# One queue for all transfers, and two turned matrices stored and loaded apart, in a graph attention kernel

**Profile.** How to read it: one execution, slowest core, us unless ns; L and a number is a source line. 1 busy time by engine, 2 the same in 40 slices (tenths; PEclk the granted TensorE clock), 3 DMA queues, 4 the chain that set the end, 5 groups by cost and what they waited for, 6 DMA issues and landing times.

```text
span 1211.0 us, 19718 instructions
## 1 busy us (share of the span) xinstructions
PE 1129.0 (93%) x5569; PEld 948.7 (78%) x5569; DVE 908.6 (75%) x1784; ACT 528.5 (44%) x996; POOL 495.3 (41%) x1047
## 2 busy tenths in 40 slices
PE   8999999989999999999999999999999999999993
PEld 7878878877878878788778787887878878777872
DVE  4568777877777878777787777787877788777765
ACT  4333443444443445344445344354434444444444
POOL 1133454334454435354435355443535433435521
PEclk9999999999999999999999999999999999999996
DMA  9242355443456444365543355554446554345323
GB/s 234 47 118 75 78 166 164 142 112 117 127 165 164 142 124 108 123 163 165 152 128 110 119 151 165 156 147 118 105 133 165 165 143 119 124 108 166 131 88 139
DMA packets 141294, 162.41 MB, mean 134 GB/s; under 512 B 13008, under 2 KB 94544, under 8 KB 141264
## 3 DMA queue, kind: packets, MB, share of 16 engines
q1 hardware_dynamic: 77904, 130.58, 36.3%
q10 hardware_dynamic: 63360, 31.46, 11.7%
HBM read 112.00 MB, written 50.00 MB: 134 GB/s over the span
## 4 chain that ended last, share of the span: by engine, by line
PE 42%; DVE 24%; DMA 19%; issue 8%; SPq 4%; POOL 1%; ACT 1%; DVEq 0%; POOLq 0%; ACTq 0%
PE ring L346 27%; DMA turn_dram<-block_turned 9%; DMA whole_turned<-turn_dram 8%; PE gram_ps L380 5%; PE gram_ps L378 5%; PE gram_ps L379 5%; SPq L276 3%; DVE diag L809 3%; DVE m_l L869 2%; DVE t_lo L704 2%; DVE v_lo L704 2%; DVE block_turned L836 2%; DVE d_g L848 2%; DVE wl_raw L890 2%; DVE wg_raw L831 1%
## 5 line engine op out<-in xcount | busy, mean ns | idle before, releaser
L1146 POOL TENSOR_TENSOR xt_lo<-xt_whole,xt_hi 128x512 fp32r<-128x512 f32 x128 | 162.0, 1301 | 382.5 <-ACT xt_hi L530 382.5
L346 PE MATMUL ring<-xt_hi,u_hi 128*128 128x512 f32 x640 | 262.5, 410 | 54.6 <-DVE t_lo L704 51.8
L346 PE MATMUL ring<-xt_lo,u_hi 128*128 128x512 f32 x640 | 256.9, 401 | 0.0
L346 PE MATMUL ring<-xt_hi,u_lo 128*128 128x512 f32 x640 | 256.9, 401 | 0.0
L530 ACT ACTIVATE t_hi<-ring 128x512 fp32r<-128x512 f32 x256 | 150.1, 592 | 172.0 <-PE ring L346 168.0
L530 ACT ACTIVATE v_hi<-ring 128x512 fp32r<-128x512 f32 x128 | 76.5, 598 | 309.4 <-PE ring L367 309.4
L346 PEld LDWEIGHTS ring<-xt_hi,u_hi 128*128 128x128 f32 x640 | 124.7, 195 | 99.3 <-DVE t_lo L704 65.0
L365 PE MATMUL ring<-wvo_hi,xt_hi 128*128 128x512 f32 x512 | 199.8, 390 | 0.0
L366 PE MATMUL ring<-wvo_lo,xt_hi 128*128 128x512 f32 x512 | 199.6, 390 | 0.0
L367 PE MATMUL ring<-wvo_hi,xt_lo 128*128 128x512 f32 x512 | 199.2, 389 | 0.0
L704 DVE TENSOR_TENSOR t_lo<-ring,t_hi 128x512 fp32r<-128x512 f32 x256 | 167.7, 673 | 23.4 <-ACT t_hi L530 22.3
(11 more groups left out here) (150 smaller groups left out, 1873.9 us busy)
## 6 DMA issues: line engine op xcount, KB each, us to landing
x_blocks<-in_x ACTq DMA_DIRECT2D x120, 256.0 KB, 8.0
wo_raw<-in_x SPq DMA_DIRECT2D x64, 256.0 KB, 4.9
wv_raw<-in_x SPq DMA_DIRECT2D x64, 256.0 KB, 5.8
out_y<-wo_raw SPq DMA_DIRECT2D x64, 256.0 KB, 6.9
out_y<-wv_raw SPq DMA_DIRECT2D x64, 256.0 KB, 5.6
turn_dram<-block_turned SPq DMA_DIRECT2D x31, 512.0 KB, 3.2
whole_turned<-turn_dram SPq DMA_DIRECT2D x124, 128.0 KB, 3.0
wl_raw<-coef_dram SPq DMA_DIRECT2D x31, 512.0 KB, 5.3
```

Source lines behind the costliest of these rows:

```text
L346: last = nc.tensor.matmul(out, lhsT, rhs, start=(n == 0), stop=(n == len(pairs) - 1))
L1146: nc.gpsimd.tensor_tensor(xt_lo[parity][:, :, b], xt_whole[b][:], xt_hi[parity][:, :, b].bitcast(F32), ALU.subtract).then_inc(xt_lo_made, 1)
```

**Starting point.**

| | us |
|---|---|
| Median of 3 runs (range) | 1207.08 (1206.85 to 1210.7) |
| The profiled execution's own time | 1212.79 |
| Its span in the profile | 1211.0 |
| TensorE busy | 1129.0 (93%) |
| VectorE busy | 908.6 (75%) |
| ScalarE busy | 528.5 (44%) |
| GpSimd busy | 495.3 (41%) |
| Mean granted TensorE clock | 0.974 |

**Task.**

```python
z_l = einsum('bnd,ed->bne', h, W_lang); z_g = einsum('bnd,ed->bne', h, W_grav)
v = einsum('bnd,ed->bne', h, W_V)
zn = z_l / maximum(norm(z_l), EPS)
A_l = maximum(einsum('bnd,bmd->bnm', zn, zn), 0) * not_eye
d2 = maximum(sq + sq.T - 2 * einsum('bnd,bmd->bnm', z_g, z_g), 0)   # sq: row norms of z_g
A_g = exp(-d2 / (2 * sigma * sigma)) * not_eye
K = w_l * row_stochastic(A_l * mask) + (1 - w_l) * row_stochastic(A_g * mask)
y = layernorm(x + einsum('bnd,ed->bne', K @ v, W_O))
```

**Change tried.** The turned blocks of P and Q get tiles with P and Q apart, a DRAM buffer each and semaphores each; P's are stored and loaded as soon as P is turned. All loads of x blocks are issued by SyncE, in two halves of two graphs. SyncE's order in a group becomes: P and Q turned over, the scales, the first half of the next blocks, the reload of x, the coefficients, the store of y, the second half of the blocks. On VectorE the operations on P come ahead of the third split of v, and the edge operations between the splits of t; on ScalarE the split of K comes ahead of the splits of t and the exponential behind the first of them.

```diff
-        block_turned = sb("block_turned", [P, C, A * GB, Q])
-        whole_turned = sb("whole_turned", [P, C, A * GB, Q])
+        block_turned = sb("block_turned", [P, A, C, GB, Q])
+        whole_turned = sb("whole_turned", [P, A, C, GB, Q])
...
-            def turn_over(g):
-
-                sp.wait_ge(turned_blocks, 3 * (g + 1))
-                sp.dma_start(turn_dram, block_turned[:].rearrange("p j v r -> p j (v r)")).then_inc(turn_stored, 16)
-                sp.wait_ge(turn_stored, 16 * (g + 1))
+            def turn_over(g, m):
+
+                sp.wait_ge(turned_blocks, 3 * g + 2 + m)
+                sp.dma_start(turn_dram[m].rearrange("p j k -> p (j k)"),
+                             block_turned[:, m].rearrange("p j b r -> p (j b r)")).then_inc(turn_stored[m], 16)
+                sp.wait_ge(turn_stored[m], 16 * (g + 1))
                 for j in range(C):
-                    sp.dma_start(whole_turned[j * Q:(j + 1) * Q].rearrange("p i v r -> p i (v r)"),
-                                 turn_dram.rearrange("(i r) j k -> j r i k", r=Q)[j]).then_inc(turn_loaded, 16)
+                    sp.dma_start(whole_turned[j * Q:(j + 1) * Q, m].rearrange("p i b r -> p i (b r)"),
+                                 turn_dram[m].rearrange("(i r) j k -> j r i k", r=Q)[j]).then_inc(turn_loaded[m], 16)
...
-            def transfers(g, parity, y_before=None, x_before=None):
-
+            def transfers(g, parity, y_before=None, x_before=None, x_next=None):
+
+                if g is not LAST:
+                    for m in range(A):
+                        turn_over(g, m)
+                    scale_to_rows(g)
+                if x_next is not None:
+                    sp.wait_ge(xt_turned, GB * (g + AHEAD) + 2)
+                    blocks_of(x_next, 0)
                 if x_before is not None:
                     for b in range(GB):
 
                         sp.wait_ge(y_stored[b], 16 * (g - DEPTH))
                         sp.dma_start(x_nodes[1 - parity][:, b], x_before[b]).then_inc(x_loaded[1 - parity][b], 16)
...
                 if g is not LAST:
-                    turn_over(g)
-                    scale_to_rows(g)
...
                     coef_to_rows(g)
                 if y_before is not None:
                     store(g - DEPTH, parity, y_before)
+                if x_next is not None:
+                    sp.wait_ge(xt_turned, GB * (g + AHEAD + 1))
+                    blocks_of(x_next, 1)
...
-            def load_blocks(g, x_group):
-
-                act.wait_ge(xt_turned, GB * g)
-                for q in range(P // Q):
-                    act.dma_start(x_blocks[q * Q:(q + 1) * Q],
-                                  x_group[:, :, q * P:(q + 1) * P].rearrange("b (j p) d -> p (b j) d", p=Q))\
-                        .then_inc(blocks_loaded[q], 16)
...
-                exp_g(g)
+                if before:
+                    split_k(g - 1)
                 for t in range(NT):
                     split_t(g + 1, t)
-                    if t == 1 and before:
-                        split_k(g - 1)
+                    if t == 0:
+                        exp_g(g)
...
                 split_v(g, parity, 1)
                 if ahead:
                     turn_x(g + AHEAD, 1)
+                add_s(g)
+                mask_l(g)
                 split_v(g, parity, 2)
-                add_s(g)
-                add_d(g, before)
-                mask_l(g)
-                split_v(g, parity, 3)
+                if ahead:
+                    turn_x(g + AHEAD, 2)
                 if before:
                     sum_k(g - 1)
-                edges_g(g)
-                edges_lt(g, before)
-                edges_gt(g)
+                add_d(g, before)
+                split_v(g, parity, 3)
                 for t in range(NT):
                     split_t(g + 1, t)
-                    if t == 1 and before:
-                        split_k(g - 1)
-                    if t == 2 and ahead:
-                        turn_x(g + AHEAD, 2)
+                    if t == 0:
+                        edges_g(g)
+                    if t == 1:
+                        edges_lt(g, before)
+                    if t == 2:
+                        edges_gt(g)
                     if t == 3:
+                        if before:
+                            split_k(g - 1)
                         coefficients(g)
                         turn_coef(g, not before)
-                    if t == 5 and ahead:
+                    if t == 4 and ahead:
                         turn_x(g + AHEAD, 3)
```

More of the change, by code:

```diff
@@ L152, in attention_layernorm @@
         scale_dram = nc.dram_tensor("scale_dram", (GB, N), F32).ap()
-        turn_dram = nc.dram_tensor("turn_dram", (P, C, A * GB * Q), F32).ap()
+        turn_dram = nc.dram_tensor("turn_dram", (A, P, C, GB * Q), F32).ap()
         coef_dram = nc.dram_tensor("coef_dram", (A * GB, N), F32).ap()
@@ L192, in attention_layernorm @@
         x_loaded = [[sem(f"x_loaded{i}_{b}") for b in range(GB)] for i in range(2)]
-        blocks_loaded = [sem(f"blocks_loaded{q}") for q in range(P // Q)]
+        blocks_loaded = [[sem(f"blocks_loaded{half}_{q}") for q in range(P // Q)] for half in range(2)]
         y_stored = [sem(f"y_stored{b}") for b in range(GB)]
@@ L202, in attention_layernorm @@
         resid_made = sem("resid_made")
-        turned_blocks, turn_stored, turn_loaded = sem("turned_blocks"), sem("turn_stored"), sem("turn_loaded")
+        turned_blocks = sem("turned_blocks")
+        turn_stored = [sem("p_blocks_stored"), sem("q_blocks_stored")]
+        turn_loaded = [sem("p_blocks_loaded"), sem("q_blocks_loaded")]
         pl_copied, diag_masked, diag_made, q_made = sem("pl_copied"), sem("diag_masked"), sem("diag_made"), sem("q_made")
@@ L238, in _, with blocks_of @@
         def _(sp):
-            def blocks_of(x_group):
+            def blocks_of(x_group, half):
                 for q in range(P // Q):
-                    sp.dma_start(x_blocks[q * Q:(q + 1) * Q],
-                                 x_group[:, :, q * P:(q + 1) * P].rearrange("b (j p) d -> p (b j) d", p=Q))\
-                        .then_inc(blocks_loaded[q], 16)
+                    sp.dma_start(x_blocks[q * Q:(q + 1) * Q, half * GB * C // 2:(half + 1) * GB * C // 2],
+                                 x_group[2 * half:2 * half + 2, :, q * P:(q + 1) * P]
+                                 .rearrange("b (j p) d -> p (b j) d", p=Q)).then_inc(blocks_loaded[half][q], 16)
             for k in range(C):
@@ L248, in _ @@
             sp.dma_start(wg_raw[:], by_rows(w_grav)).then_inc(wg_loaded, 16)
-            blocks_of(x[0:GB])
+            for half in range(2):
+                blocks_of(x[0:GB], half)
             sp.dma_start(wo_raw[:], by_rows(w_o)).then_inc(wo_loaded, 16)
@@ L255, in _ @@
             sp.wait_ge(xt_turned, GB)
-            blocks_of(x[GB:2 * GB])
+            for half in range(2):
+                blocks_of(x[GB:2 * GB], half)
             sp.wait_ge(wot_made, C)
@@ L259, in _ @@
                 sp.dma_start(x_nodes[0][:, b], x[b]).then_inc(x_loaded[0][b], 16)
+            sp.wait_ge(xt_turned, 2 * GB)
+            for half in range(2):
+                blocks_of(x[2 * GB:3 * GB], half)
             x_pairs = x.rearrange("(i q b) n d -> i q b n d", q=2, b=GB)
@@ L304, in transfers @@
                         sp.dma_start(x_nodes[1 - parity][:, b], x_before[b]).then_inc(x_loaded[1 - parity][b], 16)
+                if g is 0:
+                    sp.wait_ge(w_lo_made, 3 * C)
+                    for b in range(GB):
+                        sp.dma_start(x_nodes[1][:, b], x[GB + b]).then_inc(x_loaded[1][b], 16)
                 if g is not LAST:
-                    turn_over(g)
-                    scale_to_rows(g)
[L308 to L311, removed]
                     coef_to_rows(g)
@@ L320, in _ @@
                 transfers(g, g % 2, y_before=group(y, g - DEPTH) if g >= DEPTH else None,
-                          x_before=group(x, g - 1) if g > DEPTH else None)
+                          x_before=group(x, g - 1) if g > DEPTH else None, x_next=group(x, g + AHEAD + 1))
             with sp.Fori(0, ROUNDS) as i:
-                transfers(2 * i + HEAD, 0, y_before=y_pairs[i + 1, 0], x_before=x_odd[i, 0])
-                transfers(2 * i + HEAD + 1, 1, y_before=y_pairs[i + 1, 1], x_before=x_pairs[i + 2, 0])
+                transfers(2 * i + HEAD, 0, y_before=y_pairs[i + 1, 0], x_before=x_odd[i, 0], x_next=x_pairs[i + 3, 1])
+                transfers(2 * i + HEAD + 1, 1, y_before=y_pairs[i + 1, 1], x_before=x_pairs[i + 2, 0],
+                          x_next=x_pairs[i + 4, 0])
             for g in range(NG - TAIL, NG):
-                transfers(g, g % 2, y_before=group(y, g - DEPTH), x_before=group(x, g - 1))
+                transfers(g, g % 2, y_before=group(y, g - DEPTH), x_before=group(x, g - 1),
+                          x_next=group(x, g + AHEAD + 1) if g + AHEAD + 1 < NG else None)
             for b in range(GB):
```

(37 more changed lines are left out.)

**Effect.** Run time went down by 7.0%.

The changed kernel takes 1123.64 us (median of 4 runs, 1122.95 to 1126.28) against 1208.89 us before: a ratio of 0.9297, interval 0.927 to 0.9325, or 85 us less.

What follows compares the result with a forecast made beforehand. TensorE was taken as the bound, busy 1053 of 1110 us. About 48 us idle and 17 us of clock removed, less some 10 us new waits, gave about 1152 us; forecast 1148 us with idle DMA used, range 1115 to 1190.

Steps and rivals of the forecast that it cites:

- a term of 4 us: Loads move to stretches where DMA stands idle, 612 to 618; likeliest time set at 1148 us instead of about 1152.
- P's store no longer waits, so P's load lands sooner: P's store skips the 1.18 us reduction and forming and turning Q; P's load lands some 2 to 4 us sooner.
- The edge operations move, which shortens the stretch ahead of t_lo by 3 us: On VectorE, edge operations go behind the first t_lo's, shortening the stretch ahead of t_lo by some 3 us.
- the two steps named: P's load landing some 2 to 4 us sooner, and VectorE's edge operations moved, some 3 us less ahead of t_lo.
- Each stall is paid for twice: TensorE stops for 2.43 us, then runs 3.99 us at a granted clock of 0.57.
- The sum: About 48 us idle and 17 us of clock removed, some 10 us new waits added: 55 us less, about 1152 us.
- The 10 us of new waits for the aggregation: Coefficients and the fourth turn_x still stand ahead of the last t_lo's: 0.3 us a group, some 10 us.
- 17 us for the clock: TensorE's clock of 0.98 over 1110 us is worth about 22 us; about 17 come back with the stalls.
- The danger named: P's store waits behind y and block loads; the third v_lo holds up TensorE every group: 1225 us; slower 0.09.

**Why the prediction had the direction right and the cause wrong.**

**The main cause is the place of x's reload in SyncE's queue.** With the 1 MB reload moved behind the turned blocks and the scales, and nothing else changed, the kernel took 1132.96 us against 1210.22 us before: about 77 of the 85 us. The reload's new place stood in the diff; the prediction only said that loads move to where DMA stands idle, and took 4 us for it. That is the step that failed: a term of 4 us for what was worth 77 us by itself. Before, four loads of x were issued from 593.77 on, as late as that because they wait until y's store has landed (138.3 us of such waits in all); the store of the turned blocks followed at 598.15, as soon as the blocks were turned, and ran beside them. In that group it took 4.64 us to the loads; without the reload beside it, 2.66 us. Nothing needed the reloaded x until VectorE's residual at 624.76, some 31 us after the first of those loads. Over the 31 groups SyncE's waits for that store fell from 101.4 to 69.5 us, about 1 us a group. A second part came with it: five of VectorE's operations between the sum with P's blocks and t_lo took 36.2 us less in all. That they did so because they met GpSimd's operations at other moments fits the traces (last section) but was not tested by itself.

**"P's store no longer waits, so P's load lands sooner": this step named the wrong cause.** The blocks did arrive sooner, and by more than the 2 to 4 us said: the sum with P's blocks starts 6.5 us behind the start of the diagonal's reduction instead of 12.1 us. But with P and Q stored and loaded together, in the otherwise changed kernel, the time was 1128.48 us, only some 5 us more, which is at the edge of the noise. VectorE waited 85.7 us for the blocks there, and TensorE's weight loads 6.9 us for t_lo.

**"The edge operations move, which shortens the stretch ahead of t_lo by 3 us": right in the trace, too small in the time.** Moved alone, they brought 25 us (1183.75 us); the aggregation then waited for the last t_lo's (29.3 us of waits for t_lo were left on the matmuls, of 53.3 us before). The new orders of VectorE and ScalarE together brought 51 us (1158.03 us); with them VectorE sat 156.0 us before the sum with P's blocks. The gains overlap: the new transfers alone brought 74 us (1134.74 us), the new orders alone 51 us, both 85 us. All of them relieve the same stall, and it can vanish only once. That the time came to lie in the predicted range is in part luck: the two steps named were worth about 5 us (in the otherwise changed kernel) and 25 us (alone), and the move priced at 4 us carried most of it.

**"Each stall is paid for twice": wrong for most of them.** The prediction took this from one stall, behind which the granted clock was 0.57. Of the 31 waits of TensorE's matmuls for t_lo in the steady part of the kernel before, 12 were followed by a mean clock of 0.57 to 0.67 over the next 4 us; behind the other 19 it stayed at 1.00. All 12 are among the 15 longest waits (2.43 to 2.47 us), but three of those 15 were not followed by a lower clock, among them that of the group just ahead of the one read:

```profile
578.53 0.50 PE L346 MATMUL ring<-xt_hi,u_hi 128*128 128x512 f32 x1 [2.45 <-DVE t_lo L704]
...
578.53:582.00 3.47, 3.47 (x15) 2.87 (x16) 3.47 (x6) 0.57 (x2) 0.00 (x0) 1.00 0.00 0
```

The total did fit: the idle time of TensorE in the steady part fell from 57 to 3.3 us, and the granted clock there rose from 0.98 to 1.00.

**The sum was too small by 30 us.** It took 55 us off, to 1152 us, and the likeliest time was set at 1148 us; measured were 1123.64 us, 85 us less. The 10 us of new waits for the aggregation did not come: no such wait is in the changed kernel's profile. Of the idle time 53.6 us went where 48 were taken. And the busy time of the steady part fell by 34.4 us (1053.1 to 1018.7), where the sum had 17 us for the clock; the rise from 0.98 to 1.00 over 1110 us is worth about 22 us, an estimate from these figures. The rest of that busy time was probably waiting, since the modelled ends of matmuls cover the first piece of a stall: in the profile matmuls of 0.39 us follow each other 0.23 us apart. TensorE's weight loads had waited 65.0 us for t_lo and 8.9 us for v_lo, 73.9 us in all, where its matmuls showed 53.3 and 2.6 us.

**The danger named, P's store behind y and the block loads in one queue, did not come true.** In the group read, P's loads were issued 2.03 us after P's store. With the block loads back on ScalarE's queue in the changed kernel the time was 1125.9 us, so the one queue neither cost nor gained anything that these runs resolve. The Trainium skill, "DMA: Bandwidth & Descriptors", section "Issuing engines are not separate DMA queues", says that transfers run on the same 16 DMA engines and interleave whichever engine started them. The traces agree: it mattered what was in flight beside the store (4.64 or 2.66 us), and the queue that issued the block loads changed nothing that the times resolve.

**Left open.** P's blocks apart, and the block loads in halves, were not tried alone on the kernel before. The moved reload with the new orders, but with neither of the two, was not tried either.

**What to carry to other kernels.**

When an engine waits for a small transfer, look at what was put into flight just before it: a large reload that nobody needs for another 30 us belongs behind it in the queue. Try the one-line move of a transfer before rearranging the engines' orders, and try each part alone, since the gains of parts that relieve the same stall don't add up. To size a stall of TensorE, read the waits of its weight loads beside those of its matmuls, whose modelled ends hide part of it.

**What the runs showed of the hardware that was not expected.**

VectorE's operations with two inputs in SBUF took about twice their time when one of GpSimd's had begun just before them. In the kernel before, the mask of S (`m_l`) took 1.53 us at 608.47, where GpSimd had begun to scale S at 608.04 for 1.42 us; its mean was 1311 ns. In the kernel with only the new orders it was 692 ns in the mean, although the same two operations overlapped there too: VectorE's had begun first, by 0.05 us in the lines below. So in these traces it mattered which of the two began first, and not only that they met. The splits, which read one input from PSUM, stayed at 669 to 676 ns in the kernel before, in the changed one and in that with the reload moved.

Both lines of the kernel before, from its timeline, and then the same two operations in the kernel with only the new orders:

```profile
608.04 1.42 POOL L1128 TENSOR_TENSOR wg_raw<-s_l,scale_wide 128x512 f32<-128x512 f32 x1 [1.73 <-DVE s_l L841]
...
608.47 1.53 DVE L869 SCALAR_TENSOR_TENSOR m_l<-s_l,mask 128x512 f32<-128x512 f32 x1
...
1061.66 0.69 DVE L870 SCALAR_TENSOR_TENSOR m_l<-s_l,mask 128x512 f32<-128x512 f32 x1
1061.71 1.54 POOL L1132 TENSOR_TENSOR wg_raw<-s_l,scale_wide 128x512 f32<-128x512 f32 x1 [2.95 <-DVE s_l L842]
```

The Trainium skill, "SBUF — State Buffer", section "Who interferes with whom", states that a VectorE instruction with two SBUF inputs contends with a GpSimd instruction that reads SBUF. The doubled times of the kernel before agree with it. So a transfer that lands at another moment also changes which operations of the two engines meet, and which begins first: with the reload moved, the mask, the three edge operations and the sum of K took 36.2 us less in all, beside the 32.2 us that `s_l` waited less. Long operations alone do not make the stall: in the changed kernel the mask's mean is 1189 ns, and TensorE does not wait for it.
